# Queries of a row by seven products of halves, ScalarE normalising the rows, and new orders

## The edit

In rows 1 to 15 the queries are made as the units are: seven products (`QP`) of the blocks of `a`, over the same token sums `ts`, run at the end of the row before, in the banks `chain` and `sums`. Row 0 keeps the plain queries. ScalarE seeds the second bank and saves two partial sums (`QK`, `QW`, `QO`), VectorE adds twice (`QY`, `QJ`), and the four results are rounded (`QH`, ScalarE) and split (`QL`, VectorE) as before. The scores of a half of a row wait on the `QL` of that half. In rows 1 to 15 the row is normalised by ScalarE (scale and shift) in place of VectorE; GpSimd makes the shift. `gates` has three buffers in place of four. The weight sums of `a` are made once by GpSimd. The two buffers of `prob` and the selection's scratch are packed closer. All four orders are new.

```diff
 ROW = """
...
-FH+3 FL+3 ... XL++ C+3 A5 D12 E7 L13 GS15 I7 Z7 U14 J3 PW6 D13 PR6 G+ H14 GW+ U15 GS+0 H15 GS+1 L14 PH6 TP7
-PL6 Q+0 Q+1 PW7 D14 GS+2 L15 D15 R2 R0 R1 RS2 RS1 A6 GS+3 RS0
+V+7 C+0 A4 PH5 PL5 C+1 D12 J3 H14 C+2 S7 QP+1 D13 XL++ QK+ QP+6 E7 U15 C+3 QP+2 A5 PR6 I7 QW+ QH+0 L14 G+ QL+0 Z7
+H15 L15 GW+ QP+5 TP7 D14 XR3 PW7 R2 QO+ PH6 QP+7 QP+3 QH+1 QY+ D15 QH+2 PL6 QP+4 QL+1 GS+0 QL+2 QJ+ R0 GS+1 GS+2 R1
+RS2 QH+3 RS1 RS0 QL+3 A6
...
-PRODUCTS = [piece for piece in WORK if piece[0] == "P"]
+PRODUCTS = [piece for piece in WORK if piece[0] in ("P", "QP")]
...
-        gates = sb("gates", [P, 4, TOK])
+        gates = sb("gates", [P, SPREADS, TOK])        # SPREADS = 3
...
+                if r:
+                    pool.wait_ge(rstd_ready, 2 * r + h + 1)
+                    nc.gpsimd.tensor_tensor(shift[:, half], less_mean[:, half], rstd[:, half],
+                                            ALU.mult).then_inc(shift_ready, 1)
...
+            def normalise(r, pair):                       # on ScalarE
+                act.wait_ge(shift_ready, 2 * (r - 1) + pair // 2 + 1)
+                for t in (2 * pair, 2 * pair + 1):
+                    nc.scalar.activation(tile_of(r, t), tile_of(r, t), ACT.Identity, bias=shift[:, t:t + 1],
+                                         scale=rstd[:, t:t + 1]).then_inc(xn_ready, 1)
...
+            def seed_query(r):
+                act.wait_ge(products, query_done(r, 1))
+                act.wait_ge(h_ready, NU * r - 2)
+                copy(sums, chain).then_inc(q_seeded, 1)
+            def keep_query_sum(r):
+                act.wait_ge(products, query_done(r, 6))
+                act.wait_ge(sum21, GROUPS * r)
+                copy(kept[:, 0], sums).then_inc(q_sum_kept, 1)
+            def keep_query_second(r):
+                act.wait_ge(products, query_done(r, 5))
+                copy(kept[:, 1], sums).then_inc(q_second_kept, 1)
+            def round_query(r, n):
...
+                copy(q_hi[query_at(n)], query_source(n)).then_inc(q_high, 1)
...
+            def query_22(r):
+                dve.wait_ge(products, query_done(r, 7))
+                dve.wait_ge(q_second_kept, r)
+                nc.vector.tensor_tensor(kept[:, 1], chain, kept[:, 1], ALU.add).then_inc(q_sum22, 1)
+            def query_21(r):
+                dve.wait_ge(products, query_done(r, 4))
+                dve.wait_ge(q_sum_kept, r)
+                nc.vector.tensor_tensor(kept[:, 0], chain, kept[:, 0], ALU.add).then_inc(q_sum21, 1)
+            def query_low(r, n):
+                dve.wait_ge(q_high, Q_ROUNDED["QH", r, n])
+                nc.vector.tensor_tensor(q_lo[query_at(n)], query_source(n), q_hi[query_at(n)].bitcast(F32),
+                                        ALU.subtract).then_inc(q_low, 1)
...
             def scores(r, i):
-                if i % 4 == 0:
+                if i % 4 == 0 and r == 0:
                     pe.wait_ge(ring_free, max(job_done("Q", r, i // 2 + o) for o in range(2)))
+                elif i % 4 == 0:
+                    pe.wait_ge(q_low, max(query_split(r, n) for n in range(4) if Q_HALF[n] == i // 4))
...
+            def query_product(r, n):
...
+                hi, lo = a_hi[:, left], a_lo[:, left]
+                nc.tensor.matmul(to, hi, right[0], start=opens, stop=False, skip_group_check=True)
+                nc.tensor.matmul(to, hi, right[1], start=False, stop=False, skip_group_check=True)
+                nc.tensor.matmul(to, lo, right[0], start=False, stop=True,
+                                 skip_group_check=True).then_inc(products, 1)
```

More of the change, by code:

```diff
@@ L51 @@
[L51 to L55, removed]
@@ L56 @@
-PH6 H14 GS+0 L14 Z7 TP7 H15 PL6 Q+0 Q+1 L15 PW7 D14 D15 R2 R0 R1 GS+1 GS+2 RS0 RS1 A6 GS+3 RS2
+B3 Q2 S0 E0 C1 B4 B5 I0 P01 C2 Z0 TP0 C3 B8 P02 S1 G E1 BL7 I1 PW0 B6 Z1 BL8 PR0 PH0 P06 TP1 S2 PL0 W0 S3 GW QB GS0
+E2 M+04 GS1 U0 P05 PW1 O0 Q3 I2 H0 L0 GS2 PR1 Z2 A0 P03 U1 P07 Y0 N+1 H1 PH1 TP2 U2 D0 P04 L1 GS3 H2 XR2 PL1 N+0 J0
+GS4 D1 E3 L2 P11 M+48 U3 I3 K1 TV+0 D2 P16 W1 PW2 H3 Z3 GS5 A1 TP3 PR2 P12 GS6 TW+0 N+2 N+3 U4 PH2 TV+1 PL2 PW3 L3
+P15 H4 TW+1 O1 S4 TR+0 E4 L4 P17 PR3 D3 GS7 Y1 A2 P13 TR+1 I4 U5 U6 D4 Z4 H5 TP4 L5 H6 PW4 P14 L6 J1 S5 PH3 D5 GS8
@@ L57 @@
+GS+0 RS1 GS+1 A6 RS0 QL+1 QJ+ QH+3 QL+2 RS2 GS+2 QL+3
 """
 ROW = """
[L59 to L66, removed]
-PL6 Q+0 Q+1 PW7 D14 GS+2 L15 D15 R2 R0 R1 RS2 RS1 A6 GS+3 RS0
+P01 M+04 K0 S0 PR-7 P06 P02 U0 W0 P05 E0 M+48 O0 I0 H0 Z0 P07 PH-7 L0 TP0 N+0 Y0 PW0 PL-7 P03 GS3 U1 N+1 S1 N+2 H1
@@ L76 @@
-PL6 GS15 D12 P34 H14 PW7 J3 L14 PR7 XR0 D13 A6 U15 H15 D14 L15 PH7 PL7 R2 D15 R0 A7 RS0 R1 R3 RS2 RS1 RS3
+P01 K0 S0 P02 E0 PR-7 U0 I0 S1 P06 GS3 Z0 TP0 H0 P07 L0 W0 S2 PH-7 P05 D0 PW0 PL-7 O0 Y0 E1 P03 I1 XR2 A-7 Z1 U1 H1
+PR0 PH0 TP1 PW1 U2 L1 H2 P04 PL0 J0 R-3 E2 S3 P11 I2 L2 K1 D1 U3 GS4 P16 GS5 Z2 PR1 A0 D2 W1 P15 H3 TP2 PW2 PH1 PL1
+P12 U4 L3 D3 GS6 O1 P13 PR2 E3 I3 H4 P17 Z3 TP3 L4 U5 Y1 A1 H5 PW3 S4 L5 PH2 PL2 GS7 U6 D4 GS8 P14 J1 E4 D5 H6 PR3
+I4 A2 Z4 P21 TP4 L6 U7 PW4 PH3 S5 PL3 K2 D6 GS9 H7 P22 P26 E5 U8 I5 PR4 A3 Z5 L7 W2 TP5 S6 P27 P25 H8 PH4 PL4 O2 D7
@@ L109 @@
 HALF = NT // 2
-N_CHOICE = 9
+N_CHOICE = 10
 GROUPS = 4
@@ L117 @@
 HALF_OF = (0, 1, 1, 0)
+Q_HALF = HALF_OF
+SPREADS = 3
 RING = [piece for piece in WORK if piece[0] in ("T", "V", "Q", "G")]
@@ L129, with query_done, query_split @@
 LOW_NUMBER = {piece: n + 1 for n, piece in enumerate(LOWS)}
+Q_ROUNDED = {piece: n + 1 for n, piece in enumerate(piece for piece in WORK if piece[0] == "QH")}
+Q_SPLIT = {piece: n + 1 for n, piece in enumerate(piece for piece in WORK if piece[0] == "QL")}
 def product_done(r, g, n):
     return PRODUCT_NUMBER["P", r, g, n]
+def query_done(r, n):
+    return PRODUCT_NUMBER["QP", r, n]
+def query_split(r, n):
+    return Q_SPLIT["QL", r, n]
 def freed_by(work):
@@ L161, in assign_banks @@
             banks = longest_free((1, 2, 4, 5) if work in START else RING_BANKS, n),
-        elif work[0] == "P" and work[3] in (1, 7):
+        elif (work[0] == "P" and work[3] in (1, 7)) or (work[0] == "QP" and work[2] in (1, 7)):
             banks = 0,
@@ L228, in sem @@
             return ctx.enter_context(nc.semaphore(name))
-        a_hi, a_lo = (sb(f"a_{s}", [P, DC, D], F32R) for s in ("hi", "lo"))
+        a_hi, a_lo = (sb(f"a_{s}", [P, FACTORS, P], F32R) for s in ("hi", "lo"))
         wv_hi, wv_lo = (sb(f"wv_{s}", [P, DC, VW], F32R) for s in ("hi", "lo"))
@@ L275, in build @@
         raw = gates[:].rearrange("p a c -> p (a c)")
[L276 to L285, removed]
+        wqt_raw, wkt_raw = (raw[:, n * TOK:(n + 1) * TOK].rearrange("p (c n) -> p c n", c=DC) for n in range(2))
+        a_raw = raw[:, 2 * TOK:3 * TOK]
+        wvs_raw = prob[:, 0:DC * VW]
+        early_a = v_hi[:, 1, 0, 0:P], v_lo[:, 1, 0, 0:P]
+        spare = prob[:, S - P - TOK:S - P]
         up_raw = xres[:].rearrange("p a b -> p (a b)")
@@ L292, in up_block @@
             return up_raw[:, k * HID + hidden * TOK:k * HID + (hidden + 1) * TOK]
-        s1_raw, s3_raw = prob[:, 0, 0:TOK], prob[:, 0, TOK:2 * TOK]
+        s1_raw, s3_raw = (prob[:, S - P + n * TOK:S - P + (n + 1) * TOK] for n in range(2))
         s2_raw, s4_raw = raw[:, 0:TOK], raw[:, TOK:2 * TOK]
@@ L299, in build, with a_block, a_part, first_weights @@
                    (s4_raw, up_block(0, 1), s2_raw, ALU.subtract)]
+        def a_block(o, c):
+            return a_raw[:, c * D + o * P:c * D + (o + 1) * P]
+        q1_raw, q3_raw, q2_raw, q4_raw = (spare[:, n * P:(n + 1) * P] for n in range(4))
+        a_sums = [(q1_raw, a_block(1, 0), a_block(1, 1), ALU.add),
+                  (q3_raw, a_block(0, 0), a_block(1, 0), ALU.subtract),
+                  (q2_raw, q1_raw, a_block(0, 0), ALU.subtract),
+                  (q4_raw, a_block(0, 1), q2_raw, ALU.subtract)]
+        def a_part(n):
+            both = lambda a, m: a[:, m:m + 2].rearrange("p a b -> p (a b)")
+            if n == 0:
+                return a_lo[:, 2:4], a_hi[:, 2:4], a_raw.rearrange("p (c o n) -> p o c n", c=DC, o=2)[:, 0]
+            if n == 1:
+                return a_lo[:, 4], a_hi[:, 4], a_block(1, 1)
+            if n == 2:
+                return early_a[1], early_a[0], a_block(1, 0)
+            m = (0, 5)[n - 3]
+            return both(a_lo, m), both(a_hi, m), spare[:, (n - 3) * 2 * P:(n - 2) * 2 * P]
+        def first_weights(o, c):
+            if (o, c) == (1, 0):
+                return early_a
+            n = {(0, 0): 2, (0, 1): 3, (1, 1): 4}[o, c]
+            return a_hi[:, n], a_lo[:, n]
+        def query_at(n):
+            return slice(None), n // 2, slice(Q_HALF[n] * TOK, (Q_HALF[n] + 1) * TOK)
+        def query_source(n):
+            return (chain, sums, kept[:, 1], kept[:, 0])[n]
         def piece(n):
@@ L339, in half_of, with prob_of @@
             return xt[:, r % 2, c, h * TOK:(h + 1) * TOK].rearrange("p (t a k) -> p t a k", t=HALF, a=BANDS)
+        def prob_of(i):
+            first = (S - P) * (i % 2)
+            return prob[:, first:first + (i + 1) * P]
```

(145 more changed lines are left out.)

73 lines of the change are left out of this document (43 added, 30 removed).

## The computation

```python
x = L0_attn_x
xn = _layernorm(x, axis=-1)
# attention, one head of width 256, causal
q, k, v = xn @ Wq, xn @ Wk, xn @ Wv
weights = softmax(where(causal, q @ k.T / sqrt(256), -inf))
attn = weights @ v
# 16 experts of 64 hidden units, the best 4 of a token are used
sel_probs = sigmoid(xn @ expert_sel.T)
sel_val, sel_index = top_k(sel_probs, 4)
sel_val = sel_val / clip(sel_val.sum(-1), 1e-9) * route_scale
ffn = sum over the 4 of sel_val * (relu(xn @ keys[e]) @ values[e])
return x + attn + ffn
```

## Baseline

| what | value |
|---|---|
| time, median of 3 | 1319.25 us (1317.33 to 1320.14) |
| profiled execution, its own time | 1319.47 us |
| its span | 1317.6 us |
| PE busy | 1293.5 us (98%), 8491 matmuls |
| weight loads busy | 1194.9 us (91%) |
| DVE (VectorE) busy | 1160.7 us (88%) |
| ACT (ScalarE) busy | 699.7 us (53%) |
| POOL (GpSimd) busy | 228.0 us (17%) |
| chain that ended last | PE 92%, DVE 3%, DMA 2% |
| mean granted TensorE clock | 0.997 of full speed |

### One profiled run, no edit

One profiled execution on the slowest core, in us unless ns is written; L12 is line 12 of the kernel. 1 busy time (PEld: TensorE's weight loads), 2 busy tenths in 40 slices (PEclk: granted clock), 3 DMA queues, 4 the chain that ended last, 5 costly groups with the idle time before them and its releaser, 6 DMA issues.

```text
span 1317.6 us, 24171 instructions
## 1 busy us (share of the span) xinstructions
PE 1293.5 (98%) x8491; PEld 1194.9 (91%) x8491; DVE 1160.7 (88%) x2596; ACT 699.7 (53%) x1424; POOL 228.0 (17%) x177
## 2 busy tenths in 40 slices
PE   5899999999999999999999999999999999999998
PEld 4798999999999999999999999999999999999998
DVE  7898998989889898998989989899898989989765
ACT  5464554645555465554545546455564645546453
POOL 4211111112111111212111111121211111121011
PEclk9899999999999999999999999999999999999999
DMA  3556646455564656645656465565646566455444
GB/s 124 163 163 195 190 141 211 149 190 188 186 189 136 202 176 196 190 147 188 183 179 191 142 202 157 190 188 174 193 139 203 169 205 192 145 186 176 143 151 150
DMA packets 192089, 230.09 MB, mean 175 GB/s; under 512 B 40672, under 2 KB 141024, under 8 KB 191968
## 3 DMA queue, kind: packets, MB, share of 16 engines
q1 hardware_dynamic: 153072, 179.25, 44.6%
q10 hardware_dynamic: 38896, 49.29, 11.2%
HBM read 157.17 MB, written 71.30 MB: 173 GB/s over the span
## 4 chain that ended last, share of the span: by engine, by line
PE 92%; DVE 3%; DMA 2%; SPq 1%; issue 1%; ACT 0%; ACTq 0%; POOL 0%; DVEq 0%
PE ps L1003 9%; PE ps L1005 9%; PE ps L1004 9%; PE ps_acc L1152 9%; PE ps_acc L1154 9%; PE ps_acc L1150 9%; PE ps L1127 8%; PE ps L1128 8%; PE ps L1129 7%; PE ps_acc L1084 5%; PE ps_acc L1086 5%; PE ps_acc L1085 5%; DMA prob<-square_scratch 1%; SPq L461 1%; DMA square_scratch<-prob 0%
## 5 line engine op out<-in xcount | busy, mean ns | idle before, releaser
L573 POOL TENSOR_TENSOR h_lo<-hid,h_hi 128x512 fp32r<-128x512 f32 x128 | 178.5, 1394 | 958.1 <-ACT h_hi L587 958.1
L1154 PE MATMUL ps_acc<-dn_hi,h_lo 128*128 128x256 f32 x1024 | 289.5, 283 | 0.0
L1152 PE MATMUL ps_acc<-dn_lo,h_hi 128*128 128x256 f32 x1024 | 289.4, 283 | 0.0
L1150 PE MATMUL ps_acc<-dn_hi,h_hi 128*128 128x256 f32 x1024 | 289.0, 282 | 0.0
L587 ACT ACTIVATE h_hi<-hid 128x512 fp32r<-128x512 f32 x256 | 160.8, 629 | 137.9 <-DVE hid L877 81.7
L1150 PEld LDWEIGHTS ps_acc<-dn_hi,h_hi 128*128 128x128 f32 x1024 | 195.2, 191 | 7.7 <-issue 0.5
L1152 PEld LDWEIGHTS ps_acc<-dn_lo,h_hi 128*128 128x128 f32 x1024 | 195.5, 191 | 6.3
L1154 PEld LDWEIGHTS ps_acc<-dn_hi,h_lo 128*128 128x128 f32 x1024 | 195.5, 191 | 0.0
L1084 PE MATMUL ps_acc<-v_hi,pt_hi 128*128 128x256 f32 x576 | 162.8, 283 | 0.7 <-DVE pt_lo L850 0.7
L1086 PE MATMUL ps_acc<-v_hi,pt_lo 128*128 128x256 f32 x576 | 162.7, 282 | 0.0
L1085 PE MATMUL ps_acc<-v_lo,pt_hi 128*128 128x256 f32 x576 | 162.6, 282 | 0.0
(11 more groups left out here) (128 smaller groups left out, 3112.9 us busy)
## 6 DMA issues: line engine op xcount, KB each, us to landing
gates<-gate_scratch SPq DMA_DIRECT2D x512, 128.0 KB, 3.4
xres<-in_x ACTq DMA_DIRECT2D x64, 256.0 KB, 4.2
out<-xres ACTq DMA_DIRECT2D x64, 256.0 KB, 4.6
xp<-in_xs ACTq DMA_DIRECT2D x15, 1024.0 KB, 6.1
square_scratch<-xp SPq DMA_DIRECT2D x30, 512.0 KB, 3.0
xp<-square_scratch SPq DMA_DIRECT2D x30, 512.0 KB, 5.2
square_scratch<-prob SPq DMA_DIRECT2D x16, 512.0 KB, 3.8
prob<-square_scratch SPq DMA_DIRECT2D x16, 512.0 KB, 6.1
```

What stands on the lines that cost most here:

```text
L573: nc.gpsimd.tensor_tensor(h_lo[:, 1], hid[:, 1], h_hi[:, 1].bitcast(F32), ALU.subtract).then_inc(h_low_odd, 1)
L1150: nc.tensor.matmul(to, hi, dn_hi[:, hc], start=opens and t == 0, stop=False, skip_group_check=True)
L1152: nc.tensor.matmul(to, hi, dn_lo[:, hc], start=False, stop=False, skip_group_check=True)
L1154: ins = nc.tensor.matmul(to, lo, dn_hi[:, hc], start=False, stop=closes, skip_group_check=True)
```

## On the chip

The kernel needs nearly the same time, 0.46% more.

| what | before | after |
|---|---|---|
| time, median | 1319.25 us (1317.33 to 1320.14) | 1325.33 us (1323.81 to 1325.99) |
| ratio | | 1.0046, 95% interval 1.0035 to 1.0056 |
| span of the profiled execution | 1317.6 us | 1324.2 us |

The account below looks back on a forecast made before the run. The prediction took TensorE to bound the kernel, busy for 239.85 of 240 us in the steady rows. Its sum was 1319.25 - 10.4 (45 matmuls gone) + 1 (new stalls) = 1309.8 us, with a range of 1305.5 to 1316.5.

Parts of the forecast that it names:

- Matmuls that go away shorten the kernel one for one, as long as the new order feeds the engine without gaps.: TensorE, fifteen rows: 45 matmuls go at 0.23 us each, 10.4 us, or 0.69 us of each 80 us row.
- I put 1 us against the gain.: Allowance against the gain: 0 to 0.3 us a row at the row's seam, first row a few us either way.
- The seam between rows: Row start: last query quarter takes 3.3 us, TensorE has 3.2 us to cover it; gap 0 to 0.3 us a row.
- What is added is off that path.: VectorE and ScalarE keep slack: VectorE net about 1.7 us less of 72 a row, ScalarE 4.9 us more on 43.
- The way to the other side: Seam, seven query products or gate buffers stall TensorE over 0.7 us a row; 1.2 gives about 1327 us; slower 0.07.

## Looking back

### Why the prediction was wrong

The prediction took off 10.4 us for 45 matmuls and allowed 1 us for new stalls, at the seam between two rows and in the first row. The stalls came to 16 us, most of them in a place that it had not looked at.

The main cause is this. The hidden units of the experts are made in groups of seven products, and between the products of a group ScalarE copies partial sums out of the banks. In the kernel before, the first group of a row had other TensorE work between its products: the scores of a tile (six matmuls of 256 columns, 0.7 us) between the third and the fourth product, and a plain query job (six matmuls of 512 columns, 1.4 us) between the fourth and the next. The change took the two plain query jobs of the front of a row (12 matmuls, 2.8 us) to the end of the row before, where all seven query products now stand, and its new order put those scores behind the group. So four products of the group follow each other, and TensorE waits between them: 0.57 us in each of 14 rows, about 8 us. Of it 0.33 us stand where the scores were, 0.16 us at the product ahead of which the query job stood, and 0.08 us between. With smaller stalls elsewhere a row has 0.87 us more of them, against the 0.69 us that three matmuls fewer are worth, and the first row adds 4.4 us.

Two runs show that the waits are real and that missing work makes them. Two spare matmuls a row put between those products in the changed kernel, 6.4 us of added work, left the time at 1324.8 us beside 1325.3. And in the kernel before, moving just the two query jobs to the end of the row before, with no work changed, took 1341.3 us beside 1318.2 on that chip, 23 us more. What these runs do not show is a changed kernel with the work back in place and the time regained.

Point by point:

- "Matmuls that go away shorten the kernel one for one, as long as the new order feeds the engine without gaps." The term was right in size: 45 went, 0.23 us each, 10.4 us. The condition did not hold, and this step failed. That TensorE was busy for 239.85 of 240 us says nothing of a new order: the old one was full because it contained fillers, and the change moved them. In the changed kernel the same stretch shows 239.59 us busy, with 13 matmuls fewer.
- "I put 1 us against the gain." That is the term that was mis-sized. Distances between matmul starts beyond their usual length grew by 16.1 us: 4.4 us in the first row, 11.7 us in the others.
- The seam between rows was named as the new risk, with a gap of 0 to 0.3 us. There is none: in the changed kernel the last matmul of the row's last attention piece starts at 525.56 us, the next row's first product at 525.68 and its first scores at 526.38, with no distance longer than usual, while the last query split ended at 525.85. The gaps opened 3 us later, in a group of products whose arithmetic the change does not touch.
- "What is added is off that path." The sums were right: VectorE went from 72.4 to 70.5 us a row (1.7 us less was forecast), ScalarE from 43.1 to 48.2 (4.9 us more was forecast). On ScalarE that is partly luck, as one normalisation took 0.52 us and not 0.39. With the normalisation put back on VectorE, in the changed order, the gaps of the first group stayed and the kernel took 1343.7 us, 18 us more than the changed one; so its place on ScalarE does not make these gaps.
- The way to the other side had the right threshold, stalls of over 0.7 us in each row (0.87 us came), and a chance of 7% for slower. The places that it named were not where they came: the seam has no gap, and in a steady row no distance among the seven query products is longer than the kernel before has in that place (0.08 us, at the first product behind the transpose of the gates). The longest new wait is for ScalarE's copy, not for a gate buffer.

The first repair failed. With the scores alone put back between the third and the fourth product, the gap there closed, and gaps of 0.3 and 0.4 us opened at the first down product and at the next group: 1330.8 us, 5 us more, where 5 to 6 us less had been expected. And with both the scores and one query job put behind that group in the kernel before, it took 1345.1 us, 27 us more, where 7 to 8 had been expected. In both traces the later waits are for VectorE's splits and additions. How far a delay in the front of a row spreads could not be sized from the first gap.

What stays open: the 4.4 us of the first row, without which the kernel would still not be faster. The new order brings the second pair of transposes 4.2 us later (16.4 us in place of 12.2). With the old first-row order in the changed kernel the first transpose of the gates came back to 37.7 us (changed 43.8), but as many longer distances remained later in the row, and the kernel took 1329.8 us. Which share belongs to the order and which to the added work was not told apart. Nor was an order tried that gives the front other fillers; that the saving of seven products for eight can be had is not shown.

### What to carry to other kernels

When an engine is full, ask which of its work fills waits. Before work is taken out or moved, look at what stands beside it: a piece between two dependent steps can be worth more than its own length, and a piece taken from a place that waits can be worth nothing. A test is cheap: put spare work of the same size there, and see whether the time moves.

Read the distance from start to start, not the busy share. Here both kernels were 98% busy on TensorE, and in 240 us their busy times differ by 0.26 us, while three rows hold 2.6 us more of stalls. The length of a row, from one instruction that comes once in it to the next, shows the same without any choice of a usual distance.

### What the runs showed of the hardware

- A matmul of 512 columns that starts behind a short wait is followed by the next after 0.31 to 0.34 us, not 0.23. In the changed kernel, from the second row on, this holds for all 45 first matmuls of a product that started over 0.04 us late, while of the 566 that did not 538 were followed after 0.22 to 0.24 us. So such a wait costs 0.08 to 0.11 us more than the wait itself; it was seen behind waits for ScalarE's copy (0.31 and 0.33 us) and for VectorE's addition (0.34 us, with the scores put back).
- A handoff from TensorE through ScalarE's copy of 128x512 and back took 1.08 us, counted from the start of the last matmul before it: P05's last started at 529.56 us, the copy ran from 529.99 to 530.59, and P03 started at 530.64. With the query jobs moved to the end in the kernel before, the same two products are 1.08 us apart with nothing between them (451.21 to 452.29). After that last matmul's own 0.23 us, one product of three (0.69 us) does not cover it.
- On ScalarE one normalisation of 128x256 took 0.52 us (62.0 us for 120), more than the 0.39 us of a copy of that shape out of the matmul banks.
